# Norms and rounding on ScalarE, W2's transform spread over all steps, and one projection tile a step in a two-layer Flamingo kernel

## The chip, the cores and the metric

The kernel runs on one core of a Trainium2 chip. A core has five engines with a queue each: TensorE (PE in the rows; PEld is its weight load), VectorE (DVE), ScalarE (ACT), GpSimd (POOL) and SyncE (SP), which here issues all the DMAs. They share an SBUF of 128 partitions, and TensorE writes to eight PSUM banks. The metric is the device time of one execution in microseconds.

## The reference

There are four sequences (b) of 512 tokens (L) with 512 channels, and two layers. Each layer adds a gated Mamba block over a context of 256 channels, and then a gated feed-forward block.

```
x = x + tanh(g_xattn[0]) * ssm0(ctx, z=layernorm(x))
x = x + tanh(g_ffn[0])   * moe0(layernorm(x))        # two of eight experts for all tokens
x = x + tanh(g_xattn[1]) * ssm1(ctx, z=layernorm(x))
x = x + tanh(g_ffn[1])   * ffn1(layernorm(x))        # fwht(silu(x W1) * (x W3)) W2

ssm: u     = silu(conv4(in_proj_w @ ctx) + conv_b)    # 512 inner channels
     dt_lo, B, C = x_proj_w @ u
     delta = softplus(dt_proj_w @ dt_lo + dt_proj_b)
     state = state * exp(delta * A) + (delta * u) * B  # 16 states a channel, over t
     y     = (sum over states of state * C + D * u) * silu(z)
```

The router of moe0 sums the logits of all tokens, so it can start only when ssm0 is done for all four sequences. The Walsh-Hadamard transform in ffn1 is applied to W2 instead of the hidden layer.

## The kernel before

The kernel has four stages: layer 0's Mamba pipeline, which the change is about; the experts with layer 1's scans beside them; a short normalisation; and layer 1's feed-forward part.

**The pipeline.** Channels lie on partitions, 128 to a tile, so a sequence has four channel tiles (`et`). The 16 states of a tile are scanned two at a time over 512 steps of t. One such scan is a step `m` of the pipeline: 8 to a tile, 32 to a sequence (a batch), 128 in all. Inside a batch steps have the number `s`, 0 to 31. For step m
- ScalarE computes `exp(delta * A)` into one of three buffers (`exp_chunk`, L1001), two steps ahead,
- TensorE multiplies `delta * u` by B with diagonal matrices into one of two pairs of PSUM banks (`bx`, L636), one step ahead. It waits for scan m-2, which read that pair,
- VectorE scans (`scan0`, L1319) from these into one of four state buffers,
- GpSimd multiplies by C (`times_c`, L1691),
- TensorE adds the two states up by transposing into a bank (`sum_states`, L656), three steps later; at the start of each tile it puts the D term there (L651).

VectorE then multiplies the sum of a finished tile by silu(z) and adds it to x (`gate`, L1327 and L1329).

**The work beside.** Every engine has a function `beside(b, s)` that a step ends with. It says which other operations the engine does in that step, so the order on each engine is written out by hand. This work is
- for the next two Mamba inputs, layer 1's for this batch (`j1`) and layer 0's for the next (`j0`): `in_proj` (L567), a convolution of four taps (`tap0` on ScalarE, L906; `taps` on VectorE, L1239), silu (L911), `x_proj` (L575), `dt_proj` (L589) and softplus. Softplus is `soft_in` and `soft_out` on ScalarE and then a chain of additions: for j0 on VectorE (`chain_a`, `chain_b`, L1251 to L1258, the last of which is the product with u), for j1 on GpSimd (L1697 to L1702). The chain adds relu and corrects the rounding of 1 + e (L1252, L1698: add 1, subtract 1, with a rounding to f32 between),
- z: mean and variance of x (`moments`), `norm_z` on VectorE (L1285), a transpose (`turn_z`) and silu,
- the router's input of the batch before: `moments`, `norm_x` on VectorE (L1294), `turn_x`, a copy split into two f16 parts (`copy_x` on ScalarE, `lo_x` on VectorE, L1300) and `logits` (L610, copied by `copy_logits`),
- the transform of W2 in 32 products, 16 for each of its two passes: a load into one buffer, `hadamard` on TensorE (L622), `hadamard_hi` on ScalarE, in the second pass (batches 2 and 3) also the remainder `hadamard_lo` on VectorE (L1310), and a store. SyncE issues loads and stores in its one queue, between others that wait too.

All matmul results of the work beside go into two PSUM banks in turn. `spare` gives the next bank and waits until the use before last has been read.

Of the kernel before, what the change touches and what calls it, by code (L numbers as in the profile page):

```python
# [79 lines left out]
def build(nc, d):  # L80
# [120 lines left out]
    stats0, std0, stats1, std1 = (sem(n) for n in ("stats0", "std0", "stats1", "std1"))  # L201
# [62 lines left out]
    use_bank = {}  # L264

# [3 lines left out]
    def _(sp):  # L269
# [87 lines left out]

        load_ctx(0)
# [182 lines left out]
    def _(pe):  # L541
# [59 lines left out]
        def turn_x(b, t):  # L601
            bk = spare(("x", b, t), xf_done, TT * b + t + 1)
# [57 lines left out]
        def beside(b, s):  # L660
# [1121 lines left out]
```

## Time and profile before

| | |
|---|---|
| median of 3 runs | 2224.03 us (2220.18 to 2227.36) |
| the profiled execution | 2227.76 us, span 2226.0 us |
| TensorE busy in the span | 1948.7 us, 88% |
| VectorE busy | 1650.8 us, 74% |
| ScalarE busy | 1005.1 us, 45% |
| GpSimd busy | 520.5 us, 23% |
| chain that ended last | VectorE 43%, TensorE 37%, ScalarE 6% |

The shares are those of the whole span; the stages differ. From about 800 us on the experts keep TensorE and VectorE nearly full, and GpSimd is almost idle. The pipeline of layer 0 lies before that. A row of a group gives an operation's line, engine, output and inputs, the count, the busy time and the mean of one in ns, and behind the last bar the engine's idle time just ahead of these operations with what ended most of it.

### The profile page before, as it was taken

The page shows a single profiled execution, that of the slowest core. Times are in us where ns is not written, and L with a number is a line of the kernel's source. Part 1 is how long each engine was busy: PE and PEld are TensorE (multiplying, and loading weights), DVE is VectorE, ACT ScalarE, POOL GpSimd, SP SyncE. Part 2 cuts the span into 40 slices and gives each one's busy share as a digit, 9 for nine tenths or more (in the row PEclk, how much of TensorE's full clock was granted, in tenths as well). Part 3 has the DMA queues.
Part 4 walks back from the last instruction along what each step waited for, and adds up shares of the span by engine and source line. Part 5 has one row for each costly group of instructions (what it writes and reads, how often), then busy time and mean ns, then how long its engine had stood idle before and what let it go on. Part 6 is the DMA issues. An engine that isn't in the chain of part 4 may idle for free.

```text
span 2226.0 us, 26438 instructions
## 1 busy us (share of the span) xinstructions
PE 1948.7 (88%) x10514; PEld 1179.1 (53%) x10514; DVE 1650.8 (74%) x1368; ACT 1005.1 (45%) x1372; POOL 520.5 (23%) x214
## 2 busy tenths in 40 slices
PE   3788888888789659998999899989974999999999
PEld 1676776676678535554545455545543444444444
DVE  2877877876798569999999999999986544433333
ACT  3466566565456235554545454545533333222222
POOL 1578567657648401001000000000000000000000
PEclk7898889998889879999999999999985999999999
DMA  4113213311401281114214311421112012121111
GB/s 130 46 43 106 96 32 117 119 47 61 152 20 30 81 325 53 53 68 192 70 54 157 142 53 53 170 90 52 53 56 99 26 57 75 57 95 58 57 56 38
DMA packets 92574, 185.69 MB, mean 83 GB/s; under 512 B 10994, under 2 KB 27634, under 8 KB 88370
## 3 DMA queue, kind: packets, MB, share of 16 engines
q1 hardware_dynamic: 92466, 184.20, 23.8%
q8 instruction: 74, 1.21, 0.2%
q14 instruction: 34, 0.28, 0.0%
HBM read 152.32 MB, written 31.85 MB: 83 GB/s over the span
## 4 chain that ended last, share of the span: by engine, by line
DVE 43%; PE 37%; issue 7%; ACT 6%; POOL 4%; DMA 2%; SPq 1%; DVEq 0%; ACTq 0%; POOLq 0%
PE ps L764 24%; DVE st L1499 12%; DVE st L1514 6%; DVE st L1505 6%; DVE st L1319 4%; PE ps L636 4%; DVE pool L1239 3%; DVE pool L1533 2%; PE ps L656 2%; DVE x_sb L1541 2%; POOL st L1691 2%; DVE pool L1520 2%; PE ps L567 1%; ACT pool L1135 1%; PE ps L575 1%
## 5 line engine op out<-in xcount | busy, mean ns | idle before, releaser
L764 PE MATMUL ps<-pool 128*128 128x512 f16 x3840 | 848.9, 380 | 49.4 <-DVE x_sb L1541 21.8
L764 PEld LDWEIGHTS ps<-pool 128*128 128x128 f16 x3840 | 374.5, 98 | 496.7 <-DVE x_sb L1541 31.0
L1319 DVE TENSOR_TENSOR_SCAN st<-dA,ps 128x1024 f32<-128x1024 f32 x128 | 290.8, 2279 | 131.5 <-PE ps L656 114.7
L1691 POOL TENSOR_TENSOR st<-st,bc 128x1024 f32<-128x1024 f32 x128 | 316.6, 2479 | 240.0 <-DVE st L1319 239.2
L636 PE MATMUL ps<-bc,x_sb 128*128 128x128 f32 x2048 | 289.1, 301 | 48.1 <-DVE st L1319 46.7
L636 PEld LDWEIGHTS ps<-bc,x_sb 128*128 128x128 f32 x2048 | 276.2, 215 | 91.9 <-issue 61.2
L1499 DVE TENSOR_TENSOR_SCAN st<-dA,st 128x2048 f32<-128x2048 f32 x64 | 283.5, 4430 | 1.6
L1103 ACT ACTIVATE dA<-pt,negA 128x511 f32<-128x511 f32 x256 | 161.8, 709 | 194.6 <-DVE st L1499 182.0
L1001 ACT ACTIVATE dA<-x_sb,negA 128x511 f32<-128x511 f32 x256 | 169.2, 714 | 167.0 <-DVE st L1319 166.6
L1729 POOL TENSOR_TENSOR pt<-pt 128x512 f32<-128x512 f32 x16 | 49.4, 3085 | 763.9 <-DMA pt<-prep 763.9
L1646 DVE SCALAR_TENSOR_TENSOR pool<-ps,bc 128x512 f32<-128x512 f32 x64 | 44.2, 691 | 188.2 <-ACT bc L1206 188.2
L764 PE MATMUL ps<-bc,pool 128*128 128x512 f16 x768 | 177.9, 382 | 1.8 <-DVEq L252 1.8
L764 PE MATMUL ps<-bc 128*128 128x512 f16 x768 | 176.2, 379 | 0.0
L1124 ACT ACTIVATE pool<-ps,b1s 128x512 f32<-128x512 f32 x128 | 87.8, 686 | 189.5 <-DVE pool L1533 176.2
L1206 ACT ACTIVATE bc<-ps 128x512 f32<-128x512 f32 x64 | 38.2, 597 | 275.0 <-PE ps L764 275.0
L1505 DVE TENSOR_TENSOR st<-st,bc 128x2048 f32<-128x2048 f32 x64 | 146.7, 2293 | 0.0
L1514 DVE TENSOR_TENSOR st<-pt,bc 128x2048 f32<-128x2048 f32 x64 | 146.0, 2282 | 0.7 <-DMA bc<-bc 0.6
L656 PE MATMUL ps<-ident,st 128*128 128x128 f32 x1024 | 142.8, 286 | 0.0
L784 PE MATMUL ps<-ident,st 128*128 128x128 f32 x1024 | 125.0, 276 | 17.4 <-DVE st L1505 17.3
L784 PEld LDWEIGHTS ps<-ident,st 128*128 128x128 f32 x1024 | 115.3, 142 | 32.3 <-DVE st L1505 26.9
L656 PEld LDWEIGHTS ps<-ident,st 128*128 128x128 f32 x1024 | 126.9, 150 | 1.7 <-issue 1.7
L764 PEld LDWEIGHTS ps<-bc,pool 128*128 128x128 f16 x768 | 75.5, 98 | 91.1 <-issue 4.4
(139 smaller groups left out, 2036.6 us busy)
## 6 DMA issues: line engine op xcount, KB each, us to landing
pool<-in_w SPq DMA_DIRECT2D x33, 1024.0 KB, 5.4
bc<-bc SPq DMA_DIRECT2D x32, 1024.0 KB, 10.4
bc<-bc SPq DMA_DIRECT2D x32, 512.0 KB, 5.5
pool<-in_W1T SPq DMA_DIRECT2D x9, 1024.0 KB, 7.2
bc<-in_W3T SPq DMA_DIRECT2D x9, 1024.0 KB, 9.5
pt<-prep SPq DMA_DIRECT2D x16, 512.0 KB, 6.4
pool<-w2h SPq DMA_DIRECT2D x16, 512.0 KB, 4.9
pool<-in_inw SPq DMA_DIRECT2D x8, 512.0 KB, 4.1
```

The costliest lines, as they stand in the source:

```text
L636: last = mm(bank[2 * (m % 2) + n][:, k * P:k * P + P], qT[:, u % ET, k, :], diagB[:, NS * c + n, k, :], start=True, stop=True)
L656: last = mm(bk[:, k * P:k * P + P], h0[:, m % NH, n, k * P:k * P + P], ident[:, :], is_transpose=True, start=False, stop=True, skip_group_ ...
L764: ins = mm(out, wt[a], tok[b], start=(first and m == 0), stop=(last_k and m == 2))
L784: last = mm(bank[7][:, t * P:t * P + P], st[:, c % 2, n, t * P:t * P + P], ident[:, :], is_transpose=True, start=False, stop=True, skip_gr ...
L1001: last = A(dA0[:, m % ND, n, 1:], delta0[:, et, 1:], ACT.Exp, scale=negA[0][:, et, NS * c + n:NS * c + n + 1])
L1103: last = A(dA[:, slot, n, 1:], delta, ACT.Exp, scale=negA[l][:, et, CH * c + n:CH * c + n + 1])
L1124: A(h32[:, f % 2], bank[f][:, :], ACT.Gelu_apprx_tanh, bias=b1s[:, k * FT + f:k * FT + f + 1], scale=1 / (S_X * S_W)).then_inc(h_full, 1)
L1319: V.tensor_tensor_scan(flat(h0[:, m % NH]), flat(dA0[:, m % ND]), ps[:, o:o + 2 * L], 0.0, ALU.mult, ALU.add).then_inc(scan_done, 1)
L1499: V.tensor_tensor_scan(flat(st[:, s]), flat(dA[:, s]), flat(st[:, s]), 0.0, ALU.mult, ALU.add).then_inc(dA_free[s], 1)
L1505: V.tensor_tensor(st[:, s], st[:, s], bc[:, 1, CH * c:CH * c + CH, :], ALU.mult).then_inc(p_ready[s], 1)
L1514: V.tensor_tensor(st[:, s], pt[:, et % 2, 2:3, :].to_broadcast([P, CH, L]), bc[:, 0, CH * c:CH * c + CH, :], ALU.mult).then_inc(bx_ready[s ...
L1691: G.tensor_tensor(h0[:, m % NH, :, :], h0[:, m % NH, :, :], cb0[:, NS * c:NS * c + NS, :], ALU.mult).then_inc(c_done, 1)
```

## The change

- `norm_z` and `norm_x` move from VectorE to ScalarE, as one activation with scale 1/std and bias -mean/std. VectorE computes that bias (`shift`, `shiftz`).
- The rounding of 1 + e moves to ScalarE (`round_one`): for VectorE's chain one activation, with the subtraction of 1 put into the next VectorE operation; for GpSimd's chain two activations. Two semaphores (`relu_added`, `round_done`) hand the chain over and back, and the product with u is a function of its own (`chain_q`).
- `lo_x` reads the turned x from PSUM, so `turn_x` gets its bank back when `lo_x` is done, no longer when `copy_x` is.
- `in_proj`, `tap0` and `taps` take one channel tile a step in four consecutive steps, where they took two in every second or third; `x_proj` is split into two halves in two steps.
- W2's products sit in the steps of `HAD_STEPS`. SyncE's load and store for each go in one call, `next_had`, between its other transfers, and these are put in another order.
- Most of the other work beside moves by some steps to fit.

```diff
+    HAD_STEPS = (1, 6, 10, 13, 22, 25, 28, 31)
...
+        def next_had(i):
+            if i + 1 != 16 and i + 1 < 32:
+                load_had(i + 1)
+            store_had(i)
+            if i + 1 == 16:
+                load_had(16)
...
         def turn_x(b, t):
-            bk = spare(("x", b, t), xf_done, TT * b + t + 1)
+            bk = spare(("x", b, t), xlo_done, TT * b + t + 1)
...
+        def round_one(j, h):
+            act.wait_ge(relu_added, 2 * j + h + 1)
+            ins = A(flat(rv), flat(ev), ACT.Identity, bias=onec[:, 0:1])
+            if j % 2:
+                own.link(ins)
+                ins = A(flat(rv), flat(rv), ACT.Identity, bias=minus[:, 0:1])
+            ins.then_inc(round_done, 1)
+
+        def norm_z(b, t):
+            if t == 0:
+                act.wait_ge(inv0, b + 1)
+            if t >= 2:
+                act.wait_ge(zt_done, ET * b + t - 1)
+            elif b >= 2:
+                act.wait_ge(xt_done, TT * (b - 2) + t + 3)
+            A(ztmp[:, t % 2, :], x_of(b, t), ACT.Identity, bias=shiftz[:, t:t + 1], scale=rstdz[:, t:t + 1]).then_inc(zn_done, 1)
...
             if s == 26:
                 if more:
                     soft_out(j0, 0)
-                hadamard_hi(8 * b + 2)
-            if s in (27, 28, 29):
-                hadamard_hi(8 * b + s - 24)
+                if b:
+                    copy_x(b - 1, 1)
...
+            if s - 1 in HAD_STEPS:
+                hadamard_hi(8 * b + HAD_STEPS.index(s - 1))
...
         def chain_a(j, h):
             dve.wait_ge(sp_done, 2 * j + h + 1)
             to = flat(delta0[:, 2 * h:2 * h + 2, :])
-            own.link(V.tensor_tensor(to, to, flat(rv), ALU.add))
-            own.link(V.tensor_scalar(flat(rv), flat(ev), 1.0, 1.0, ALU.add, ALU.subtract))
-            own.link(V.tensor_tensor(flat(rv), flat(ev), flat(rv), ALU.subtract))
+            V.tensor_tensor(to, to, flat(rv), ALU.add).then_inc(relu_added, 1)
 
         def chain_b(j, h):
             to = flat(delta0[:, 2 * h:2 * h + 2, :])
-            own.link(V.tensor_tensor(to, to, flat(rv), ALU.add))
+            dve.wait_ge(round_done, 2 * j + h + 1)
+            own.link(V.scalar_tensor_tensor(out=flat(rv), in0=flat(rv), scalar=-1.0, in1=flat(ev), op0=ALU.add, op1=ALU.subtract))
+            own.link(V.tensor_tensor(to, to, flat(rv), ALU.subtract))
+
+        def chain_q(j, h):
+            to = flat(delta0[:, 2 * h:2 * h + 2, :])
             V.tensor_tensor(flat(ev), to, flat(ring[:, j % 3, 2 * h:2 * h + 2, :]), ALU.mult).then_inc(chain_done, 1)
...
-            V.tensor_tensor(xTs[:, 1, :, o], xTf[:, :, :], xTs[:, 0, :, o], ALU.subtract).then_inc(xlo_done, 1)
+            turned = use_bank[("x", b, t)][:, :].rearrange("p (k t) -> p k t", k=KD)
+            V.tensor_tensor(xTs[:, 1, :, o], turned, xTs[:, 0, :, o], ALU.subtract).then_inc(xlo_done, 1)
...
+            if s - 1 in HAD_STEPS:
+                hadamard_lo(8 * b + HAD_STEPS.index(s - 1))
...
             gp.wait_ge(sp_done, 2 * j + h + 1)
-            own.link(G.tensor_tensor(flat(lv), flat(lv), flat(rv), ALU.add))
-            own.link(G.tensor_scalar(flat(rv), flat(ev), 1.0, 1.0, ALU.add, ALU.subtract))
-
-        def delta1_b():
+            G.tensor_tensor(flat(lv), flat(lv), flat(rv), ALU.add).then_inc(relu_added, 1)
+
+        def delta1_b(j, h):
+            gp.wait_ge(round_done, 2 * j + h + 1)
             own.link(G.tensor_tensor(flat(rv), flat(ev), flat(rv), ALU.subtract))
```

TensorE's instructions in the first batch, from the first projection for layer 1 on (`ps<-pool` of 128x512 is a projection, `ps<-bc,x_sb` is bx, `ps<-pool` of 128x128 the D term, `ps<-ident,st` a sum). Before:

```order
L567 MATMUL ps<-pool 128x512 x4
L636 MATMUL ps<-bc,x_sb 128x128 x8
L651 MATMUL ps<-pool 128x128 x4
L656 MATMUL ps<-ident,st 128x128 x8
L636 MATMUL ps<-bc,x_sb 128x128 x8
L656 MATMUL ps<-ident,st 128x128 x8
L567 MATMUL ps<-pool 128x512 x4
```

And now, at the same place:

```order
L576 MATMUL ps<-pool 128x512 x2
L650 MATMUL ps<-bc,x_sb 128x128 x8
L665 MATMUL ps<-pool 128x128 x4
L670 MATMUL ps<-ident,st 128x128 x8
L576 MATMUL ps<-pool 128x512 x2
L650 MATMUL ps<-bc,x_sb 128x128 x8
L670 MATMUL ps<-ident,st 128x128 x8
L576 MATMUL ps<-pool 128x512 x2
```

Two tiles (x4) stood ahead of one bx, and the next two came two steps later; now each step has one tile (x2).

VectorE's instructions around the softplus chain in batch 1 (the rows with `st<-dA,ps` are scans; L1251 to L1258 are the chain). Before:

```order
L1319 SCALAR_TENSOR_TENSOR st<-dA,ps 128x1024
L1251 TENSOR_TENSOR x_sb<-x_sb,pt 128x1024
L1252 TENSOR_SCALAR pt<-pt 128x1024
L1253 TENSOR_TENSOR pt<-pt 128x1024
L1319 SCALAR_TENSOR_TENSOR st<-dA,ps 128x1024
L1257 TENSOR_TENSOR x_sb<-x_sb,pt 128x1024
L1258 TENSOR_TENSOR pt<-x_sb,pool 128x1024
```

And now (L1287 to L1297 are the chain):

```order
L1343 SCALAR_TENSOR_TENSOR st<-dA,ps 128x1024
L1287 TENSOR_TENSOR x_sb<-x_sb,pt 128x1024
L1343 SCALAR_TENSOR_TENSOR st<-dA,ps 128x1024
L1292 SCALAR_TENSOR_TENSOR pt<-pt 128x1024
L1293 TENSOR_TENSOR x_sb<-x_sb,pt 128x1024
L1343 SCALAR_TENSOR_TENSOR st<-dA,ps 128x1024
L1297 TENSOR_TENSOR pt<-x_sb,pool 128x1024
```

The chain lay behind two scans, three operations and two; it now lies behind three, with four operations, and ScalarE's rounding falls between the first and the second.

SyncE's queue in batch 1, where W2's tiles are loaded (`dA<-in_W2T`) and stored (`y<-dA`); `bc<-bc` loads rows of C, `xT<-pool` stores the turned x. Before:

```order
L314 DMA bc<-bc 128x1024
L332 DMA xT<-pool 128x4x512 x2
L347 DMA dA<-in_W2T 128x512
L352 DMA y<-dA 128x512
L314 DMA bc<-bc 128x1024
L347 DMA dA<-in_W2T 128x512
L352 DMA y<-dA 128x512
L314 DMA bc<-bc 128x1024
```

And now:

```order
L351 DMA dA<-in_W2T 128x512
L356 DMA y<-dA 128x512
L318 DMA bc<-bc 128x1024 x2
L302 DMA x_sb<-in_x 128x4x512
L318 DMA bc<-bc 128x1024
L351 DMA dA<-in_W2T 128x512
L356 DMA y<-dA 128x512
L318 DMA bc<-bc 128x1024 x4
L336 DMA xT<-pool 128x4x512 x2
```

A W2 tile came with every load of C; now several other transfers lie between two tiles, and the store of the turned x comes last in the batch.

## Rows read from the trace of the kernel before

**Rows 1.** Stretches: the batches. Length, busy PE, PEld, DVE, ACT, POOL, granted clock, DMA, GB/s.
```profile
64.50:229.70 165.20, 140.55 (x890) 112.66 (x889) 129.40 (x86) 96.98 (x133) 122.40 (x51) 0.92 0.19 59
229.70:409.00 179.30, 150.97 (x965) 123.33 (x964) 142.99 (x110) 104.06 (x143) 119.03 (x49) 0.90 0.27 88
409.00:596.80 187.80, 153.89 (x964) 124.73 (x962) 144.95 (x115) 104.17 (x143) 119.81 (x50) 0.89 0.27 83
596.80:757.50 160.70, 135.19 (x908) 117.24 (x908) 122.99 (x91) 81.72 (x116) 101.50 (x41) 0.89 0.18 58
```

**Rows 2.** The scan's line: VectorE's idle time before it, by releaser (us, times).
```profile
  PE ps L656: 114.7, 55
  ACT dA L1001: 14.5, 4
```

**Rows 3.** Timeline of TensorE, two places in batch 1: start, us, instruction.
```profile
247.32 1.95 PE L636 MATMUL ps<-bc,x_sb 128*128 128x128 f32 x16
249.10 1.04 PE L656 MATMUL ps<-ident,st 128*128 128x128 f32 x8
249.98 3.60 PE L567 MATMUL ps<-pool 128*128 128x512 f32 x8
253.41 1.95 PE L636 MATMUL ps<-bc,x_sb 128*128 128x128 f32 x16
...
296.71 1.12 PE L622 MATMUL ps<-dA,pool 128*128 128x512 f32 x2
297.67 1.95 PE L636 MATMUL ps<-bc,x_sb 128*128 128x128 f32 x16
```

**Rows 4.** Timeline of VectorE in batch 1: moments, then two scans.
```profile
275.82 2.46 DVE L1263 BATCH_NORM_STATS2 bnst<-x_sb 128x6 f32<-128x512 f32 x4
...
278.61 4.43 DVE L1319 TENSOR_TENSOR_SCAN st<-dA,ps 128x1024 f32<-128x1024 f32 x2
```

**Rows 5.** Groups of VectorE by line, from 0 to 760 us.
```profile
L1239 DVE SCALAR_TENSOR_TENSOR pool<-ps,par,pool 128x511 f32<-128x511 f32 (+2 forms) x96 | 67.4, 741 | 18.8 <-ACT pool L906 17.6
L1329 DVE SCALAR_TENSOR_TENSOR x_sb<-pool,gates,x_sb 128x512 f32<-128x512 f32 x15 | 27.5, 1831 | 0.5
L1285 DVE TENSOR_SCALAR yt<-x_sb,pool 128x512 f32<-128x512 f32 x16 | 24.2, 1554 | 0.1
L1258 DVE TENSOR_TENSOR pt<-x_sb,pool 128x1024 f32<-128x1024 f32 x8 | 23.6, 2954 | 0.3
L1252 DVE TENSOR_SCALAR pt<-pt 128x1024 f32<-128x1024 f32 x8 | 18.9, 2362 | 0.3
...
L1253 DVE TENSOR_TENSOR pt<-pt 128x1024 f32<-128x1024 f32 x8 | 15.0, 1876 | 0.3
L1251 DVE TENSOR_TENSOR x_sb<-x_sb,pt 128x1024 f32<-128x1024 f32 x8 | 14.6, 1823 | 15.2 <-ACT x_sb L960 15.2
L1257 DVE TENSOR_TENSOR x_sb<-x_sb,pt 128x1024 f32<-128x1024 f32 x8 | 11.4, 1427 | 0.0
...
L1327 DVE TENSOR_TENSOR pool<-ps,pool 128x512 f32<-128x512 f32 x15 | 10.0, 670 | 0.0
```

**Rows 6.** Timeline of TensorE in batch 2, a W2 product and its wait.
```profile
573.38 2.04 PE L622 MATMUL ps<-dA,pool 128*128 128x512 f32 x2 [8.64 <-DMA dA<-y]
```

**Rows 7.** Groups of ScalarE by line, from 0 to 760 us.
```profile
L1001 ACT ACTIVATE dA<-x_sb,negA 128x511 f32<-128x511 f32 x256 | 169.2, 714 | 167.0 <-DVE st L1319 166.6
L1001 ACT ACT_TABLE_LOAD x29 | 37.2, 1283 | 0.5
L906 ACT ACTIVATE pool<-ps,par 128x512 f32<-128x512 f32 x32 | 23.7, 767 | 23.8 <-PE ps L567 23.8
...
L951 ACT ACTIVATE pt<-pt 128x1024 f32<-128x1024 f32 x16 | 16.9, 1054 | 0.0
...
L978 ACT ACTIVATE pool<-ps 128x512 f32<-128x512 f32 x12 | 7.1, 590 | 0.0
```

**Rows 8.** Timeline of VectorE behind the loop, a norm with GpSimd idle.
```profile
773.52 0.55 DVE L1294 TENSOR_SCALAR yt<-x_sb,mv,rstd 128x512 f32<-128x512 f32 x1 [0.31 <-PE ps L558]
```

More of the change, by code:

```diff
@@ L708, in beside @@
-            if s == 22:
-                if more:
-                    x_proj(j0)
-                if b:
-                    logits(b - 1, 2)
-            if s == 23:
-                if more:
-                    turn_b(b + 1)
-                if b:
-                    turn_x(b - 1, 3)
+            if s in (20, 21) and more:
+                x_proj(j0, s - 20)
+            if s == 21 and b:
+                logits(b - 1, 0)
+            if s == 23 and more:
+                turn_b(b + 1)
+                dt_proj(j0, 0)
@@ L1335, in beside @@
             more = b + 1 < NB
[L1336 to L1338 removed]
+            if s - 1 in HAD_STEPS:
+                hadamard_lo(8 * b + HAD_STEPS.index(s - 1))
+            if s == 0 and b:
+                hadamard_lo(8 * b - 1)
+                dve.wait_ge(x_in[b], 16)
+                moments(lambda t: x_of(b, t), mvz, stats0)
+            if s == 2 and b:
+                gate(ET * b - 1)
+                invert0(b)
+            if 3 <= s <= 6:
+                taps(j1, s - 3)
@@ L1366, in beside @@
+            if 15 <= s <= 18 and more:
+                taps(j0, s - 15)
+            if s == 19:
+                gate(ET * b + 1)
+                if b:
+                    lo_x(b - 1, 0)
+            if s == 21 and b:
                 copy_logits(b - 1, 0)
-            if s == 16 and b:
+            if s == 26 and b:
                 lo_x(b - 1, 1)
-            if s == 17 and more:
-                taps(j0, 0)
-            if s == 18 and b:
                 copy_logits(b - 1, 1)
-            if s == 19 and b:
-                norm_x(b - 1, 2)
-                norm_x(b - 1, 3)
@@ L1376, in beside @@
-            if s == 20 and more:
-                taps(j0, 1)
-            if s == 21:
-                gate(ET * b + 1)
-            if s == 23:
-                hadamard_lo(8 * b + 1)
+            if s == 27:
+                if more:
+                    chain_a(j0, 0)
+                gate(ET * b + 2)
+            if s == 28:
+                if more:
+                    chain_b(j0, 0)
+                    chain_q(j0, 0)
                 if b:
@@ L1415, in _ @@
         dve.sem_inc(diag0_ready, 1)
-        taps(0, 0)
-        taps(0, 1)
+        for et in range(ET):
+            taps(0, et)
         dve.wait_ge(x_in[0], 16)
```

359 lines of the change are left out of this document (155 added, 204 removed).

## Prediction

> **What bounds the kernel now.** I read the table of stretches first. Layer 0's pipeline, 128 steps in four batches of 32, lasts 165.2, 179.3, 187.8 and 160.7 us, 693.0 together [rows 1]; behind it the change touches only the last tiles of the router. In batch 1 TensorE is busy for 151.0 of 179.3 us and VectorE for 143.0, so neither is full. What ends VectorE's idle time ahead of a scan is mostly TensorE's state sums (114.7 us), hardly ScalarE's exponentials (14.5) [rows 2]. The code says why: scan m needs the product bx(m) and the sum of state m-4, and bx(m+1) needs scan m-1. The two engines can be about one step apart, so a step that is heavy on either makes the other wait.
>
> That gives a measure that can be tried on the kernel before: the work of each step on TensorE and on VectorE at the prices of the rows, the larger of the two, and the sum of these over the steps.
> TensorE, from start to start in its timeline [rows 3]: bx 1.78 and sum 0.88, so 2.66 in every step; two projection tiles 3.43, so 1.72 a tile, and as much for half of x_proj, which has as many matmuls of that width; a W2 tile 0.96, and as much for a dt_proj tile of the same output; a turned tile, half of a sum, 0.44; router logits taken as two turns, 0.88; the D term, half of bx, 0.9 in steps 3, 11, 19 and 27.
> VectorE: a scan 2.2 and moments 2.79, start to start [rows 4]; by groups, the taps of one tile 2.15 (three of 0.74, which overlap a little), a gate 0.67 + 1.83 = 2.5, the softplus chain 1.82, 2.36, 1.88, 1.43 and 2.95, a norm 1.55 [rows 5].
> For the kernel before the larger values sum to 162, 175, 178 and 152, 667 against the measured 693. Of the 26 that are missing, 18 lie in batches 2 and 3, where TensorE waits for W2 tiles, once for 8.64 us [rows 6]. So the measure holds within 4%, and it shows the loss: in batch 1 TensorE has 134 to do and VectorE 143, but their heavy steps lie apart. TensorE has 6.1 in steps 2, 4, 15 and 18 and 8.1 in step 11; VectorE has 8.3, 9.1, 8.1 and 8.3 in steps 4, 5, 7 and 27, and 6.5 in 3, 6, 17 and 20.
>
> **The change part by part.** *Projections.* The work is the same, but tile and taps come one a step: 2.66 + 1.72 = 4.4 on TensorE beside 2.2 + 2.15 = 4.35 on VectorE, in steps 2 to 6 and 14 to 18. Steps of 6.1 and of 6.5 turn into 4.4.
> *Taken from VectorE:* 28 norms in the loop, 28 x 1.55 = 43 us; one of the five operations of the chain, 8 x 2.36 = 19; and a part of lo_x, which now reads PSUM. The chain's new operation with two inputs is not in the trace; it lies between 1.43 and 2.95, and I take the 1.88 of the subtraction whose place it has [rows 5]. lo_x from PSUM lies between 0.67 (the gate's first half, with a PSUM source) and 1.55; I take 0.67. Operations on four elements add 0.4 a batch.
> *Given to ScalarE:* 32 norms, for which the nearest row is tap 0, with bias and scale by pointer, 0.77 (the lower end is a plain copy's 0.59), and 24 roundings of 1.05 [rows 7]: 25 + 25 = 50 us, and 8 norms and 6 roundings a batch, 12.5. The whole program has 106 table loads before and after. ScalarE was busy for 104 of 179 us in batch 1 [rows 1]; 117 of some 155 leaves it a quarter, and its exponentials run two steps ahead. I put its mean load at nothing and price its bursts below.
> *Taken from GpSimd:* one operation of a chain, twice a batch; GpSimd was not on the path, it waited for scans.
> *W2.* The products now sit in steps 1, 6, 10, 13, 22, 25, 28 and 31 of each batch; before, six of eight were in the last seven. Their 0.96 on TensorE stays. The loads and stores go between other transfers of SyncE's one queue. Three steps of 4.5 are 13.5 us for a round that took about one step of 5 plus a wait of up to 8.64 when crowded [rows 6], so most of these waits go.
>
> **The sum.** Batch 1 after, the larger value by step (T or V for the engine that has it). Steps 0 to 7: 5.0V, 3.6T, 5.1V, 5.3T, 4.4T, 4.4T, 4.35V, 5.0V, 37.1. Steps 8 to 15: 4.0V, 5.5V, 5.75V, 4.7V, 4.6T, 3.6T, 4.4T, 4.4T, 36.9. Steps 16 to 23: 4.4T, 4.4T, 4.35V, 5.5T, 4.4T, 5.3T, 3.6T, 3.9T, 35.8. Steps 24 to 31: 3.6T, 4.1T, 3.5T, 6.5V, 9.3V, 3.5T, 3.1T, 4.5T, 38.2. That is 148 where before it was 175. Batch 0, without the router's part, comes to 141, batch 2, with the second W2 pass on VectorE, to 151, batch 3, without a next batch's projections, to 130: 570 in all, 97 below the 667.
>
> To this come waits that the new order makes. (a) Step 26: lo_x and the logits of a tile stand behind ScalarE's softplus; TensorE needs that tile's bank, and VectorE, with the next scan behind it, stops at copy_logits. Exponentials 1.4, softplus 3.4 (two of 1.05 and a table load of 1.3), copies 1.2 [rows 7], lo_x 0.7 and logits 0.9 are 7.6 against the 3.5 of the list: 4 us in batches 1 and 2. (b) Step 19: a dt_proj tile waits for turn_x's bank, which lo_x now gives back behind silu_u and a gate; TensorE's next bx is queued behind it: 3 us in batches 1 and 2. (c) Step 2 in batches 2 and 3: VectorE's W2 remainder stands first behind the scan, but ScalarE's half comes behind its softplus, and the gate and scan 3 wait with it: 4 us each. (d) Step 9: the chain goes to ScalarE and back, where silu, four copies and a table load stand ahead of the rounding, and scan 10 waits: 2 us in each batch. Together 8 + 6 + 8 + 8 = 30. A step's lead hides some of it; of the old 26, the 8 in batches 0 and 1 were such waits too, and come again. I take 28: 570 + 28 = 598, 95 less than 693.
> Behind the loop turn_x also gets its bank back later, behind lo_x (0.67 and a hand-over), 1 us for each of four tiles; the last W2 tile crowds the end less, 2 back: 2 us more. In all 93 less. The profiled run took 2227.8, 3.7 above the median of 2224.0: 2135 on it, **2132** for the median.
>
> **A rule against it.** A norm took 1.55 on VectorE while GpSimd worked and 0.55 at the end, where it was idle [rows 5, 8]; tap 0, the same form on ScalarE, takes 0.77 [rows 7]. The Trainium skill, "ScalarE: Activation LUTs", section "Rules for kernel authors", says to use VectorE and not ScalarE for add and mul. The trace agrees only for the undisturbed row: beside GpSimd, VectorE is the slower of the two. As a mechanism of this kernel (rival 5): had a norm cost VectorE 0.55 throughout, the larger values of before would sum to 644 and the gain would be 22 smaller, 2154; but then 49 us of the measured 693 would have no place.
>
> **Rivals.** (1) *The waits vanish.* The one step of lead hides (a) to (d), and steps with V next to steps with T overlap (27 and 28 ahead of 29 and 30): 570, so 2224 - 123 + 2 = 2103. For it: the idle time of both engines in batch 1 [rows 1] was as much waiting as they could ever win. Against it: (a) and (b) hang on PSUM banks, of which the side work has two.
> (2) *ScalarE paces.* In steps 19 to 22 it has 5.8, 5.1, 4.8 and 6.2 (exponentials 1.4 each, a silu of twice 0.95, softplus in and out, copies, two roundings, a norm, four table loads), 21.9 where TensorE has 18.7, and as dense a piece in steps 1 to 3 and 25 to 28. If its delay of 3 us shows in all three, in four batches, and (a) to (d) count in full: 30 + 36 = 66 in place of 28, 2170. For it: taps, copies and roundings all hang on ScalarE now. Against it: three buffers of exponentials, and 14.5 us of such stalls before [rows 2].
> (3) *Slower: W2 out of step.* All 32 products stand in TensorE's order, and each needs a load that SyncE issues only behind the waits ahead of it in its queue (x, the C rows, the turned x). Were they late by 93 / 32 = 2.9 us each, the gain would be gone; at 5 us each it is 2132 + 160 = 2292. For it: one came 8.64 late before [rows 6], and the tile of step 1 is loaded behind the store of xT at the batch's end. Against it: elsewhere three steps lie between two products, where before it was one.
> (4) *The list is not reached.* Each step passes through three engines, and the chain of hand-overs keeps it near 5, half of the gain: 2178 to 2210.
>
> **How the numbers follow.** Forecast (2115 to 2155, rival 5's 2154 in it with 0.03) 0.55; rival 1 (2090 to 2115) 0.15; rival 2 (2155 to 2185) 0.20; rival 4 0.06, of which 0.01 within 0.3%; slower 0.04. A measurement of this kernel can tell 0.3%, about 7 us. Faster 0.95, same 0.01, slower 0.04. The range leaves out 0.05 at the low end and 0.10 at the high: 2098 to 2185. The bounds of the unknown prices lie in it: the chain's new operation at 2.95 adds 8 us in all, at 1.43 it takes 3.
>
> **What would show it.** Right: first to last scan in about 600 us, the batches some 145, 157, 161 and 136; steps 3 to 6 and 15 to 18 near 4.4; VectorE busy some 60 us less in the loop; TensorE waiting for W2 under 10 us in all; its granted clock in the loop no lower than the old 0.89 to 0.92 [rows 1]. Wrong on the waits: no idle time at lo_x, copy_logits or the W2 remainder. Wrong on the prices: norms on ScalarE well over 0.8, the chain's new operation near 3. Wrong altogether: scans that wait for ScalarE, or TensorE for W2, in most steps.

## The result

The changed kernel takes 2146.88 us (median of 4, 2138.97 to 2150.24) against 2223.43 for the kernel before in the same comparison: ratio 0.965, 95% interval 0.9618 to 0.9682, 76.5 us less. The forecast was 2132. The profiled execution took 2150.24, span 2148.5. Its stretches, to be read beside [rows 1] (length, busy PE, PEld, DVE, ACT, POOL, granted clock, DMA, GB/s):

```profile
59.00:202.00 143.00, 131.15 (x889) 104.71 (x888) 113.16 (x71) 103.20 (x141) 113.99 (x49) 0.98 0.23 77
202.00:366.50 164.50, 146.74 (x965) 118.10 (x964) 123.54 (x102) 116.87 (x159) 111.18 (x48) 0.93 0.28 92
366.50:540.60 174.10, 150.04 (x965) 121.27 (x964) 127.07 (x109) 116.79 (x157) 109.10 (x47) 0.91 0.29 90
540.60:678.50 137.90, 123.17 (x907) 104.68 (x906) 108.92 (x93) 95.16 (x131) 92.36 (x39) 0.99 0.19 59
```

The loop went from 693.0 to 619.5 us, where the sum had 598. The stretch ahead of it became 5.5 shorter (first scan at 59.0, before 64.5), which the sum did not have. Behind the loop 1470.0 us are left, before 1468.5. So the loop took 21.5 us more than the sum said, and the unseen gain of 5.5 ahead of it leaves the 15 between 2135 (the forecast for the profiled execution) and 2150.

One thing had no term at all. With practically the same number of matmuls (3726, before 3727) TensorE is busy in the loop for 551.1 us, before 580.6, and its granted clock is 0.91 to 0.99, before 0.89 to 0.92 [rows 1]. How much of these 29 us lay on the path was not separated.

VectorE's waits from 0 to 760 us (engine line <- releaser: us, times, longest) answer to [rows 2]; the scan is now L1343:

```profile
DVE st L1343 <- PE ps L670: 61.4, 41, 5.1
DVE dA L1334 <- ACT dA L1013: 28.5, 8, 5.0
DVE pool L1329 <- PE ps L624: 26.9, 12, 5.2
DVE pt L1292 <- ACT pt L957: 16.2, 5, 5.6
...
DVE pool L1276 <- ACT pool L897: 15.0, 7, 3.4
...
DVE st L1343 <- ACT dA L1023: 5.1, 1, 5.1
```

The scan waits half as long for the sums, and exponentials hold up one scan only. The wait of the chain for ScalarE's rounding (L1292) is new. Those of the W2 remainder (L1334, before 6.3) and of the logits (L1329, before 10.7; 17.5 of the 26.9 lie in the loop) have grown, and the taps (L1276) wait 15.0, before 17.6 [rows 5]. Inside the loop VectorE waits 61.9 us in all for results of ScalarE, before 27.5. The prices, beside [rows 5] and [rows 7]:

```profile
L1353 DVE SCALAR_TENSOR_TENSOR x_sb<-pool,gates,x_sb 128x512 f32<-128x512 f32 x16 | 30.7, 1920 | 0.6
...
L1297 DVE TENSOR_TENSOR pt<-x_sb,pool 128x1024 f32<-128x1024 f32 x8 | 14.9, 1862 | 0.1
L1292 DVE SCALAR_TENSOR_TENSOR pt<-pt 128x1024 f32<-128x1024 f32 x8 | 11.6, 1448 | 16.2 <-ACT pt L957 16.2
...
L1324 DVE TENSOR_TENSOR pool<-ps,pool 128x512 f16<-128x512 f32 x16 | 10.9, 678 | 8.4 <-ACT pool L1000 8.4
...
L957 ACT ACTIVATE pt<-pt,onec 128x1024 f32<-128x1024 f32 x16 | 18.2, 1138 | 3.4 <-POOL pt L1694 2.1 <-DVE x_sb L1287 1.3
L983 ACT ACTIVATE yt<-x_sb,pool,rstd 128x512 f32<-128x512 f32 x16 | 12.7, 802 | 0.6 <-DVE pool L1317 0.6
```

The chain's new operation took 1.45 (taken 1.88), lo_x 0.68 (0.67), a norm 0.80 (0.77), a rounding 1.14 (1.05). VectorE is busy 68 us less in the loop (60 were expected): the chain's product with u fell from 2.95 to 1.86 and its first addition (L1287) from 1.82 to 1.25, while the other addition (L1293) rose from 1.43 to 1.93, and the sum had left all three as they were. So the prices taken for moved operations hold; what was short is the waits. Three of them on TensorE in batch 1, and the slow bx behind each:

```profile
298.91 2.07 PE L603 MATMUL ps<-pool 16*128 16x512 f32 x2 [3.70 <-DVE pool L1324]
300.91 3.36 PE L650 MATMUL ps<-bc,x_sb 128*128 128x128 f32 x16
...
333.88 1.43 PE L624 MATMUL ps<-gwT,pool 128*128 128x8 f32 x8 [2.54 <-DVE pool L1324]
335.16 3.76 PE L650 MATMUL ps<-bc,x_sb 128*128 128x128 f32 x16
...
352.19 2.07 PE L636 MATMUL ps<-dA,pool 128*128 128x512 f32 x2 [6.44 <-DVE pool L1324]
354.05 3.62 PE L650 MATMUL ps<-bc,x_sb 128*128 128x128 f32 x16
```

These are steps 19, 26 and 28, and all three wait for lo_x (L1324), which gives turn_x's bank back. A bx takes 1.95 to 2.05 elsewhere [rows 3]. The granted clock behind the third wait, and for comparison in a bx of the same batch with no wait ahead of it:

```profile
354.00:357.50 3.50, 3.50 (x18) 3.45 (x17) 0.40 (x1) 1.81 (x3) 3.02 (x2) 0.50 0.53 162
306.90:308.80 1.90, 1.90 (x17) 1.88 (x17) 0.67 (x1) 1.16 (x2) 1.15 (x1) 1.00 0.03 9
```

0.50 is the lower of the two levels, 1.2 GHz. In the bx behind the other two waits the granted clock was 0.59 and 0.50. So these waits cost some 1.5 us each beyond their own length, which no term of the sum had. Not every wait does: in batch 3 TensorE waited 3.62 us for a scan, and the bx behind it ran at a granted clock of 1.00:

```profile
619.43 2.05 PE L650 MATMUL ps<-bc,x_sb 128*128 128x128 f32 x16 [3.62 <-DVE st L1343]
```

### The profile page after: what moved, and what is told of

Its sections match the earlier page's. It is cut to its first block, busy times and chain, and to the rows that moved or that the text cites. A ratio compares the mean times of both kernels' runs of the same rounds, so it can differ in the third digit from the quotient of the medians.

```text
span 2148.5 us, 26428 instructions
## 1 busy us (share of the span) xinstructions
PE 1917.3 (89%) x10514; PEld 1148.9 (53%) x10514; DVE 1583.8 (74%) x1337; ACT 1053.5 (49%) x1428; POOL 474.8 (22%) x206
## 4 chain that ended last, share of the span: by engine, by line
PE 41%; DVE 38%; issue 8%; ACT 6%; POOL 4%; DMA 2%; SPq 1%; DVEq 0%; ACTq 0%; POOLq 0%
PE ps L755 27%; DVE st L1496 12%; DVE st L1511 6%; DVE st L1502 6%; PE ps L650 5%; DVE st L1343 3%; DVE pool L1530 2%; PE ps L670 2%; POOL st L1688 2%; PE ps L576 2%; DVE x_sb L1538 2%; POOL bc L1679 1%; DVE pool L1517 1%; ACT pool L1173 1%; ACT dA L1023 1%
## 5 line engine op out<-in xcount | busy, mean ns | idle before, releaser
L1343 DVE TENSOR_TENSOR_SCAN st<-dA,ps 128x1024 f32<-128x1024 f32 x128 | 290.8, 2278 | 68.8 <-PE ps L670 61.4
L650 PEld LDWEIGHTS ps<-bc,x_sb 128*128 128x128 f32 x2048 | 256.9, 202 | 75.0 <-issue 43.5
L650 PE MATMUL ps<-bc,x_sb 128*128 128x128 f32 x2048 | 270.3, 288 | 16.0 <-DVE st L1343 14.9
L1726 POOL TENSOR_TENSOR pt<-pt 128x512 f32<-128x512 f32 x16 | 39.8, 2486 | 773.4 <-DMA pt<-prep 773.4
L1162 ACT ACTIVATE pool<-ps,b1s 128x512 f32<-128x512 f32 x128 | 87.8, 686 | 193.2 <-DVE pool L1530 177.3
L775 PE MATMUL ps<-ident,st 128*128 128x128 f32 x1024 | 125.3, 276 | 16.8 <-DVE st L1502 16.7
L670 PE MATMUL ps<-ident,st 128*128 128x128 f32 x1024 | 135.2, 276 | 0.0
L775 PEld LDWEIGHTS ps<-ident,st 128*128 128x128 f32 x1024 | 115.9, 142 | 31.9 <-DVE st L1502 25.8
L755 PEld LDWEIGHTS ps<-bc 128*128 128x128 f16 x768 | 75.2, 98 | 90.6
## 6 DMA issues: line engine op xcount, KB each, us to landing
bc<-bc SPq DMA_DIRECT2D x32, 1024.0 KB, 10.1
```

The lines of the kernel that those rows point to most:

```text
L650: last = mm(bank[2 * (m % 2) + n][:, k * P:k * P + P], qT[:, u % ET, k, :], diagB[:, NS * c + n, k, :], start=True, stop=True)
L670: last = mm(bk[:, k * P:k * P + P], h0[:, m % NH, n, k * P:k * P + P], ident[:, :], is_transpose=True, start=False, stop=True, skip_group_ ...
L755: ins = mm(out, wt[a], tok[b], start=(first and m == 0), stop=(last_k and m == 2))
L775: last = mm(bank[7][:, t * P:t * P + P], st[:, c % 2, n, t * P:t * P + P], ident[:, :], is_transpose=True, start=False, stop=True, skip_gr ...
L1162: A(h32[:, f % 2], bank[f][:, :], ACT.Gelu_apprx_tanh, bias=b1s[:, k * FT + f:k * FT + f + 1], scale=1 / (S_X * S_W)).then_inc(h_full, 1)
L1343: V.tensor_tensor_scan(flat(h0[:, m % NH]), flat(dA0[:, m % ND]), ps[:, o:o + 2 * L], 0.0, ALU.mult, ALU.add).then_inc(scan_done, 1)
```

## Experiments

Time in the loop by groups of steps, all four batches, from the starts of the scans in each VectorE timeline (the loop is that of the profiled execution, the median that of all):

| kernel | 0-2 | 3-7 | 8-10 | 11-15 | 16-23 | 24-31 | loop | median |
|---|---|---|---|---|---|---|---|---|
| before | 46.5 | 149.9 | 40.4 | 93.4 | 187.7 | 175.0 | 693 | 2223 |
| changed | 62.2 | 94.1 | 68.3 | 87.5 | 145.5 | 161.9 | 620 | 2147 |
| undo_pairs | 61.9 | 95.0 | 72.4 | 94.8 | 137.1 | 160.2 | 621 | 2148 |
| undo_round | 61.2 | 94.6 | 72.6 | 87.9 | 142.4 | 168.3 | 627 | 2153 |
| undo_norms | 60.5 | 109.9 | 60.8 | 87.6 | 150.1 | 164.0 | 633 | 2161 |
| order_only | 60.7 | 111.5 | 72.0 | 94.8 | 144.6 | 177.1 | 661 | 2187 |
| chain_back | 61.2 | 115.4 | 49.6 | 96.2 | 139.0 | 161.3 | 623 | 2148 |
| undo_lo | 62.6 | 93.9 | 68.3 | 87.8 | 139.4 | 155.2 | 607 | 2130 |
| before_norms | 47.7 | 137.7 | 38.3 | 100.7 | 190.0 | 176.5 | 691 | 2221 |
| before_taps | 47.1 | 149.5 | 39.4 | 93.5 | 170.6 | 179.7 | 680 | 2211 |

The gain lies in steps 3 to 7 (-56) and 16 to 23 (-42); 0 to 2 and 8 to 10 give 44 back.

### Projections: two tiles at a time again

```diff
-            if 2 <= s <= 5:
-                in_proj(j1, s - 2)
+            if s in (2, 4):
+                in_proj(j1, s - 2)
+                in_proj(j1, s - 1)
```
and so for j0, tap0 and taps.

> The changed kernel with in_proj, tap 0 and the other taps two tiles at a time again, in every second step (TensorE in steps 2, 4, 14, 16, ScalarE and VectorE in 3, 5, 15, 17); all else as in the changed kernel. My theory (the larger of TensorE's and VectorE's work counts in each step): steps of 6.1 and 6.5 alternate in place of 4.4, +5.2 for each of four groups and +6.3 for each of three, 40 in all: 2180 to 2190. Rival (the one step by which the engines can be apart evens out what alternates from step to step): less than +10, 2147 to 2157.

2147.66 us, ratio 0.9657 (0.9638 to 0.9675): no difference from the changed kernel. The rival holds. Steps 3 to 6 are 8.4, 2.2, 6.6 and 2.2 us in batch 1, 15 to 18 are 10.1, 2.2, 6.6 and 2.2. TensorE's timeline around step 17 shows why:

```profile
287.19 3.60 PE L576 MATMUL ps<-pool 128*128 128x512 f32 x8
290.63 1.95 PE L650 MATMUL ps<-bc,x_sb 128*128 128x128 f32 x16
292.41 1.04 PE L670 MATMUL ps<-ident,st 128*128 128x128 f32 x8
293.29 1.95 PE L650 MATMUL ps<-bc,x_sb 128*128 128x128 f32 x16
295.07 1.04 PE L670 MATMUL ps<-ident,st 128*128 128x128 f32 x8
```

And VectorE's timeline at the same time:

```profile
286.38 4.46 DVE L1347 TENSOR_TENSOR_SCAN st<-dA,ps 128x1024 f32<-128x1024 f32 x2
290.75 4.52 DVE L1280 SCALAR_TENSOR_TENSOR pool<-ps,par,pool 128x511 f32<-128x511 f32 x6
```

Two tiles run beside two scans, and their six taps beside two bx and two sums: 8.8 for two steps, the same 4.4 a step. Heavy steps one apart even out.

### Taps right behind their projection, in the kernel before

```diff
-            if s == 17 and more:
+            if s == 16 and more:
                 taps(j0, 0)
...
-            if s == 20 and more:
+            if s == 19 and more:
                 taps(j0, 1)
```
norm_x of step 19 goes to 20.

> The kernel before with one move: the two pairs of taps of layer 0's next input one step earlier (steps 16 and 19 in place of 17 and 20), so that VectorE's heavy step comes right behind TensorE's two projection tiles (steps 15 and 18); norm_x of step 19 goes to 20. My theory (heavy steps of the two engines that are at most one step apart overlap, 6.6 + 2.2 for both, and two steps apart they do not): 3.7 us for each of two pairs in three batches, 22 in all: 2198 to 2206. Rival A (only what lies on each engine counts, not when): 2219 or more. Rival B (tap 0 on ScalarE comes late, behind softplus of step 15): half, 2208 to 2216.

2210.66, ratio 0.9936 (0.992 to 0.9952), 15 less by moving two lines; rival B's range. Steps 16 to 23 fall by 17, and 24 to 31 rise by 5. In step 16 the taps stand behind ScalarE:

```profile
313.53 4.30 DVE L1239 SCALAR_TENSOR_TENSOR pool<-ps,par,pool 128x511 f32<-128x511 f32 x6 [1.88 <-ACT pool L906]
317.75 4.46 DVE L1319 TENSOR_TENSOR_SCAN st<-dA,ps 128x1024 f32<-128x1024 f32 x2
```

My theory, that heavy steps two apart are both paid, does not hold. In batch 0, which has no router work in these steps, steps 16 to 20, in which both pairs lie, take 25.7 us in the kernel before and 26.1 here. The gain stands mostly in steps 21 and 22 of batches 0 to 2 (12.4 to 8.0, 11.6 to 7.4, 13.0 to 7.4) and in step 18 of batch 1 (6.1 to 3.2). TensorE's timeline of the kernel before, in batch 1, shows what stood there:

```profile
324.53 1.87 PE L610 MATMUL ps<-gwT,pool 128*128 128x8 f32 x8 [3.34 <-DVE pool L1239]
326.25 3.76 PE L636 MATMUL ps<-bc,x_sb 128*128 128x128 f32 x16
```

TensorE waited for the bank that the taps (L1239) give back, with the next bx queued behind, and that bx came out slow. In the loop of the kernel before this happened ahead of a dt_proj (L589) and of the logits (L610):

```profile
PE ps L589 <- DVE pool L1239: 10.1, 3, 3.4
PE ps L610 <- DVE pool L1239: 6.7, 2, 3.3
```

With the taps right behind their projection these 17 us are 0.5. So late taps cost by the bank that they hold; that the distance of two heavy steps costs anything by itself is not shown.

### Norms

Back on VectorE in the changed kernel (same steps, behind the taps), and on ScalarE alone in the kernel before (same steps):

```diff
-            A(ztmp[:, t % 2, :], x_of(b, t), ACT.Identity, bias=shiftz[:, t:t + 1], scale=rstdz[:, t:t + 1])
+            V.tensor_scalar(ztmp[:, t % 2, :], x_of(b, t), mvz[:, t, 0:1], rstdz[:, t:t + 1], ALU.subtract, ALU.mult)
```

> The changed kernel with its 32 norms back on VectorE, in the steps in which ScalarE does them now (4, 5, 7, 17, 18, 22, 27). The changed kernel took 2147. My theory (a norm costs VectorE 1.55 us beside GpSimd, and lies on the path where VectorE has the longer work of a step): +1.5 in steps 4, 5, 17 and 18, +3.1 in 7, +1.55 in 27, together 4.7 in batch 0, 10.8 in batches 1 and 2, 9.6 in batch 3, 36 in all, of which ScalarE's relief may give back 5: 2178 to 2183. Rival (the undisturbed price of 0.55 holds, and ScalarE's 0.80 is the dearer): about 11 in all, and with ScalarE's relief 5, so 2147 to 2158.

> The kernel before with one part of the change alone: the 32 norms on ScalarE, in the steps in which VectorE did them (7, 9, 11, 12, 19). My theory as it stood (1.55 us each on VectorE, paid where its work of a step is the longer): 3.1 in step 7 in four batches, 3.1 in step 19 in three, 2 in step 9 in four, 30 in all: 2190 to 2200. Rival A (a norm's price depends on what GpSimd does beside it, as the kernel with the norms put back showed with 14 us for all): 10 to 18: 2206 to 2214. Rival B (in the order of before ScalarE's delays eat it): 2218 or more.

Put back: 2160.86, ratio 0.9714 (0.9695 to 0.9732), 14 more; neither 31 to 36 nor nothing. Alone on before: 2221.37, ratio 0.9985 (0.9972 to 0.9998), 1.4 less; rival B. VectorE's timeline with the norms put back (L1285), in steps 5 and 7 of batch 1 (the last row is two norms):

```profile
231.94 0.68 DVE L1285 TENSOR_SCALAR yt<-x_sb,pool 128x512 f32<-128x512 f32 x1
...
239.13 3.02 DVE L1285 TENSOR_SCALAR yt<-x_sb,pool 128x512 f32<-128x512 f32 x2
```

GpSimd's times_c at the same places:

```profile
229.96 2.37 POOL L1674 TENSOR_TENSOR st<-st,bc 128x1024 f32<-128x1024 f32 x1 [2.62 <-DVE st L1320]
...
239.35 2.51 POOL L1674 TENSOR_TENSOR st<-st,bc 128x1024 f32<-128x1024 f32 x1 [2.03 <-DVE st L1320]
```

Behind the taps the norm meets only the end of times_c (at 232.33) and costs 0.68. In step 7 the first of two norms starts ahead of times_c and takes 0.52; the second starts beside it, takes 2.58 and ends 0.29 after it. The kernel before has the same two prices, from 0.52 to 2.60. So 1.55 [rows 5] is the mean of two prices in the old places, not the price of a norm; in the new places the 28 norms of the loop take 27 us together. The Trainium skill, "GPSIMD Engine Reference", section "1. Specifications", says that GpSimd shares its SBUF interfaces with VectorE, with contention for operations in a 2-port mode or with two SBUF inputs. The trace agrees: scans and taps, one of whose inputs is in PSUM, keep their time, 2.25 to 2.29 and 0.72 to 0.75 all through the changed kernel.

Alone on before, step 7 fell from 7.9 to 5.0 as priced (-12 in steps 3 to 7), but steps 11 to 15 rose by 7, all of it in step 11: there the scan waits for TensorE, and TensorE for the bank that ScalarE's silu of z (L918) gives back late (8.6 us in the loop, before 1.9). In batch 1 of that kernel:

```profile
281.96 1.15 PE L559 MATMUL ps<-ident,yt 128*128 128x128 f32 x8 [2.40 <-ACT pool L918]
```

So in the old order ScalarE's delay took what VectorE won, as rival B said.

### Rounding, chain and order

undo_round puts the rounding back on VectorE and GpSimd; chain_back moves `chain_a` to step 4 and `chain_b`, `chain_q` and the rounding to 5; order_only undoes norms, rounding and tiles together.

```diff
-            if s == 8:
+            if s == 4:
                 chain_a(2 * b, 1)
-            if s == 9:
+            if s == 5:
                 chain_b(2 * b, 1)
-            if s == 10:
                 chain_q(2 * b, 1)
```

> The changed kernel with the rounding of 1 + e back on VectorE (in step 8 and 27, one operation more) and GpSimd; nothing waits for ScalarE inside the chain. My theory as revised by the trace after (the round trip loses 4.9, 1.8, 2.8 and 2.7 us at step 9, 12 in all, and the extra operation costs 2.4 in seven steps in which VectorE has the longer work, 17 in all): +5, 2147 to 2156. Rival A (what VectorE lost was all gain): +17, 2164. Rival B (the round trip costs more than it saves, because ScalarE's 24 roundings also hold up its other work): -7 or better, 2140 or less.

> The changed kernel with the softplus chain of layer 0's second half back in steps 4 and 5 beside the taps (ScalarE's rounding in step 5), where it stood before, and gone from steps 8 to 10. My theory (in steps 3 to 6 both engines are full at 4.4, in steps 8 to 10 they are not): +6.5 in steps 4 and 5 of every batch, -3 to -6 in steps 8 to 10 where the round trip to ScalarE goes: +9 in all, 2153 to 2160. Rival (the round trip behind silu costs as much as the crowding): 2147 or less.

> The changed kernel with three of its parts undone at once: norms on VectorE, rounding on VectorE and GpSimd, projections and taps two tiles at a time. What is left of the change is the order of the work in the steps (softplus chain behind the projections, taps right behind their projection, moments, gates and router tiles moved), W2's spread and lo_x from PSUM. My theory (the gain lies in the order; the parts add up as they were measured alone, 14 + 6 + 1): 2162 to 2174. Rival (each part alone was small only because the other two stood in for it): 2185 or more.

undo_round: 2153.03, ratio 0.9673 (0.9652 to 0.9694), 6 more, as expected, though the intervals overlap. Steps 8 and 27 are 2 to 3 longer, and step 9 is 0.5 to 3.6 shorter. chain_back: 2148.01, ratio 0.9655 (0.9635 to 0.9676), no difference: 21 more in steps 3 to 7, 19 less in 8 to 10, where the round trip stood behind silu, 9 more in 11 to 15 and 7 less in 16 to 23. My +9 was wrong, and the move of the chain is no gain by itself. order_only: 2186.64, ratio 0.9819 (0.98 to 0.9839). The rival holds: undone singly the three parts cost 14, 6 and 1, together 40. Of the 19 that the single ones lack, the table puts 8 into steps 24 to 31 and 6 into 16 to 23. TensorE's wait for the bank of lo_x (L1288) ahead of W2's products has grown from 13.9 to this (us, times, longest):

```profile
PE ps L636 <- DVE pool L1288: 24.5, 4, 11.0
```

It grew in the single ones too (19.4 in undo_round, 18.9 in undo_norms, 15.7 in undo_pairs), so it does not explain the surplus, whose cause stays open. The order with W2's spread and lo_x gives 39 of the 76; in steps 16 to 23 it gives all (144.6 against 145.5). Which moves of the order give the rest of the 39 was not separated: of the 56 in steps 3 to 7, 16 go with the norms and 21 with the chain's move, which steps 8 to 10 pay for.

### W2

Both kernels without W2's transform (loads, products, copies and the first stores left out; the last stores write zeros), and the changed kernel with ScalarE's half first:

```diff
+            if s - 1 in HAD_STEPS:
+                hadamard_hi(8 * b + HAD_STEPS.index(s - 1))
             if s == 1:
                 soft_in(2 * b, 1)
```

> The kernel before without W2's transform: its 32 loads, products, copies and remainders and the first pass's stores are left out (the second pass stores zeros), so the kernel's output is not that of the reference. It gives what the transform costs there. My theory: TensorE's waits for loads (27.7 us in the profile) go, and of 32 products of 0.96 most, since they stand in steps in which TensorE has the longer work: -45 to -60, 2165 to 2180. Rival (the products filled idle time and the waits were hidden by others): -20 or less, over 2204.

> The changed kernel without W2's transform, the same parts left out as in the kernel before without it (its output is not that of the reference). My theory: the change took away 18 to 22 us of waits for W2's loads and nothing else of the transform's cost, so the gap between the two kernels falls from 77 with the transform to 55 to 60 without it: 2110 to 2125 if the other one takes 2165 to 2180. Rival A: the spread relieved the crowded last steps as well, and the gap without the transform is under 45. Rival B: W2's spread won nothing (its waits only moved to PSUM banks and to ScalarE), and the gap stays at 70 or more.

> The changed kernel with one thing moved: ScalarE's half of a W2 tile stands first behind the exponentials of its step, ahead of softplus, copies and roundings. My theory (wait (c)): step 2 of batches 2 and 3 falls from 13.1 and 9.2 us to about 5.1, so -12: 2133 to 2138. The waits of 7.3 in step 14 stay, since softplus of step 13 is still ahead of it. Rival (ScalarE is full there, and what is put back is late next): step 2 gains, and steps 3 or 8 lose as much, no more than 3 us won: 2144 or more.

2185.88 (ratio 0.9829, 0.9805 to 0.9852) and 2110.08 (0.9489, 0.9469 to 0.9509). The transform costs 37 in either kernel; the gap is 76 without it and 76.5 with it. Rival B holds: on balance the spread won nothing that these runs can tell. TensorE's W2 products as a group, in the kernel before (L622):

```profile
L622 PE MATMUL ps<-dA,pool 128*128 128x512 f32 x62 | 37.6, 690 | 29.6 <-DMA dA<-y 20.7 <-DMA dA<-in_W2T 7.0 <-ACT pt L946 1.9
```

And in the changed kernel (L636):

```profile
L636 PE MATMUL ps<-dA,pool 128*128 128x512 f32 x64 | 37.0, 662 | 21.0 <-DVE pool L1324 13.9 <-DMA dA<-y 5.7 <-DMA dA<-in_W2T 0.7
```

The waits for loads went from 27.7 to 6.4, as said; 13.9 of waiting for a bank came, and on VectorE the wait at the remainder grew from 6.3 to 28.5. w2_first took 2138.03 (0.9604, 0.9585 to 0.9623), 9 less, and not the 12: step 2 of batch 3 fell from 9.2 to 6.6, that of batch 2 only from 13.1 to 12.8. Of the 8 us by which the loop is shorter, steps 0 to 2 hold 3 and steps 16 to 23 hold 5, in steps 19 and 20 of batches 1 and 2, which the theory did not name; why was not followed up. In step 2 of batch 2, in the changed kernel, TensorE waits for a load:

```profile
379.46 2.04 PE L636 MATMUL ps<-dA,pool 128*128 128x512 f32 x2 [4.74 <-DMA dA<-y]
381.30 3.62 PE L650 MATMUL ps<-bc,x_sb 128*128 128x128 f32 x16
```

It is the first tile of the second pass, loaded only when the first pass has been stored whole.

### lo_x and the four waits

```diff
-            bk = spare(("x", b, t), xlo_done, TT * b + t + 1)
+            bk = spare(("x", b, t), xf_done, TT * b + t + 1)
...
-            V.tensor_tensor(xTs[:, 1, :, o], turned, xTs[:, 0, :, o], ALU.subtract)
+            V.tensor_tensor(xTs[:, 1, :, o], xTf[:, :, :], xTs[:, 0, :, o], ALU.subtract)
```
with `copy_x` waiting for `lo_x` again.

> The changed kernel with lo_x reading the copy of the turned x in SBUF again, so that TensorE gets that bank back from ScalarE's copy. My theory (waits (b) and the wait of step 28 hang on the bank that lo_x gives back): steps 19 to 21 lose 4 and steps 28 and 29 lose 4 in batches 1 and 2, 16 in all, and lo_x itself is dearer by 0.6 in four steps of three batches, up to 7: 2135 to 2142. Rival (the bank is late anyway, because ScalarE copies late): 2147 or more.

2130.06, ratio 0.9566 (0.9546 to 0.9585), 17 less than the changed kernel: better than expected. Groups of this kernel, lo_x and TensorE's two waiting lines:

```profile
L1324 DVE TENSOR_TENSOR pool<-pool 128x512 f16<-128x512 f32 x16 | 16.9, 1058 | 8.4 <-ACT pool L1001 8.4
...
L636 PE MATMUL ps<-dA,pool 128*128 128x512 f32 x64 | 35.1, 631 | 8.9 <-DMA dA<-y 7.4 <-DMA dA<-in_W2T 0.9 <-ACT pt L937 0.6
L603 PE MATMUL ps<-pool 16*128 16x512 f32 x60 | 31.4, 629 | 1.3 <-ACT pool L1001 1.2
```

lo_x is dearer by 0.38, 6 us in all, but the waits for it are gone; in their place a turned tile (L567) waits 10.0 us for the copied logits. Of the 17, 12 lie in the loop; the rest lies ahead of it and behind it. In batch 1 step 20 falls from 6.5 to 4.2 and 29 from 6.9 to 2.2.

all_four moves `hadamard_hi`, `copy_x` and `lo_x` forward, `copy_logits` one step on and the first softplus of layer 1 behind tap 0:

```diff
             if s == 28:
+                if b:
+                    lo_x(b - 1, 2)
                 if more:
                     chain_b(j0, 0)
                     chain_q(j0, 0)
                 if b:
-                    lo_x(b - 1, 2)
                     copy_logits(b - 1, 2)
```

> The changed kernel with four moves against the waits that its trace shows: (1) ScalarE's half of a W2 tile first behind the exponentials; (2) lo_x of step 19 ahead of the gate and of step 28 ahead of the chain, copy_x of step 19 ahead of silu; (3) copy_x of step 26 ahead of softplus, and copy_logits of steps 21 and 26 one step later; (4) the first softplus of layer 1 at step 16, behind tap 0, with its rounding and GpSimd's additions moved along. My theory (each wait goes where it stands): step 2 of batch 3 -3, steps 19 to 21 -5, 26 -4 and 28 and 29 -6 in batches 1 and 2, steps 14 or 15 -3 in each batch: about -45, 2100 to 2115. Rival (ScalarE is full around these places, and what is put back is late next): -15 or less, 2130 or more.

2123.74, ratio 0.9549 (0.9529 to 0.9568), 23 less; the fastest of the kernels that leave nothing out, and half of what the waits promised. Steps 26 and 29 gained in batches 1 and 2 (8.5 to 4.6 and 6.9 to 2.2 in batch 1). Softplus only moved its wait: steps 14 and 15 fell (7.3 to 3.5 and 7.9 to 4.7), and 17 rose from 4.4 to 6.7, as tap 0 is late there now:

```profile
284.34 2.32 DVE L1277 SCALAR_TENSOR_TENSOR pool<-ps,par,pool 128x511 f32<-128x511 f32 x3 [2.19 <-ACT pool L897]
```

ScalarE was busy for 40.4 of the 48.2 us of steps 13 to 21 in the changed kernel's batch 1. All four together with the old lo_x was not tried.

## The prediction, step by step

- **The measure.** The list of batch 1 adds up to 13.7, 23.5, 15.3, 21.7, 35.9 and 38.1 in the table's groups; measured 14.4, 24.5, 16.4, 22.0, 39.9 and 47.4. It holds where no wait was put on top. But it is too high for heavy steps that alternate: it gave undo_pairs 40 more, and there were none. That it came within 4% on the kernel before was partly luck: it charges heavy steps two apart for a loss that batch 0 does not show, and leaves out 17 us of waits for the bank of the taps and the slow bx behind them.
- **"Steps of 6.1 and of 6.5 turn into 4.4."** This step failed as a cause. The 4.4 is there, but two tiles at a time average 4.4 as well. In its place the runs show the bank that late taps hold: 17 us of TensorE's waits for it, gone when the taps stand right behind their projection, 15 us on the kernel before for one layer's taps alone. The forecast's text had no such wait for before.
- **"28 norms in the loop, 28 x 1.55 = 43 us."** Mis-sized: put back they cost 14, alone on before they gain 1.4. The 1.55 was the mean of 0.52 and about 2.6, and the higher one belonged to the place beside times_c. Rival 5's rule (VectorE for add and mul; the Trainium skill, "ScalarE: Activation LUTs", section "Rules for kernel authors") is borne out by the 0.52 and 0.68 and not by the 2.58 beside GpSimd; ScalarE takes 0.80 anywhere.
- **The chain.** Its new operation took the lower bound. The rounding's move is worth 6, hardly told from nothing. The trace counts 111 table loads in both kernels, not 106; that they are as many as before is right.
- **lo_x.** I took it as a gain on VectorE and put 6 us of wait (b) against it. Together they have the wrong sign: undoing it wins 17.
- **"Most of these waits go"** (W2). They went (27.7 to 6.4), and nothing was won, as bank and remainder waits came in their place. This step failed in what it was to be worth.
- **The waits (a) to (d).** All four stand where they were put, and all are larger. (a) step 26: 8.5 and 9.7 against 3.5, 11 where 8 were set. (b) steps 19 to 21: 20.5 and 21.4 against 15.2, 11.5 for 6. (c) step 2: 13.1 and 9.2 against 5.1, 12 for 8, but the larger one is a load, not ScalarE. (d) step 9: 10.4, 7.3, 8.3 and 8.2 against 5.5, 12 for 8. That is 47 for 30; a part is the slow bx behind each. Left out were W2's bank at steps 28 and 29 (4 in each of batches 1 and 2) and softplus ahead of tap 0 at step 14 or 15 (about 3 a batch). A step's lead hides some of it: in all 619.5 - 570 = 49.5 where I took 28, the mis-sized term of the sum. It shows by batch: 143.0, 164.5, 174.1 and 137.9 us, forecast 145, 157, 161 and 136, so the excess stands in batches 1 and 2, which have (a) and (b).
- **Ahead of the loop.** Unseen: with the taps tile by tile the first bank comes back sooner, so the third projection tile of the start stands at 21.47, before at 24.53. The first scan stands at 57.1 to 59.4 in the profiles of all kernels with this start, and at 61.3 to 64.5 with the old one.
- **Rivals.** Rival 2 (ScalarE paces) came in part. ScalarE does not hold up the scans (5.1 us), but VectorE's waits for it went from 27.5 to 61.9 us, at the work beside that rival 2 named; it is nearly full in steps 13 to 21, which take in one of rival 2's pieces; and the 49.5 above the list lies nearer to rival 2's 66 than to the 28. Rival 1 did not come: the waits stayed. Rival 5's 2154 lies nearer to 2147 than 2132 does, and 28 norms at its 0.55 are 15 us, where putting them back cost 14. W2 was not out of step.

The total came out near because the list of steps contains the new order, whatever its cause, and because 5.5 us ahead of the loop made up for part of a loop that was 21.5 too long. That part is luck; the causes named in the text were in good part the wrong ones.

## What to carry over

Where two engines may be one step apart, judge a step table by sums over two neighbouring steps. For every PSUM bank that is used in turn, ask who waits until it is given back: taps two steps behind their projection cost 17 us of such waits here, and an operation made to read PSUM directly saved 0.38 us sixteen times and cost 17. A mean price can hide two: look at the single instructions, and at what the neighbour engine does beside the dear ones.

## What was not expected of the hardware

A bx of 1.95 us took 3.4 to 3.8 right behind three of TensorE's waits, of 2.5 to 6.4 us, at a granted clock of 0.50 to 0.59, and 2.05 at 1.00 behind another of 3.62. On VectorE an operation on four elements a partition took 1.63 on average:

```profile
L1316 DVE TENSOR_SCALAR rstd<-rstd 128x4 f32<-128x4 f32 x4 | 6.5, 1634 | 0.1
```

The reciprocal of the same size took 0.17. Three of the four took 2.12; one of these ran from 254.95 to 257.07, beside a times_c of GpSimd that ended at 257.04. The fourth, behind the loop with GpSimd idle, took 0.17. That GpSimd is the cause was not tried.
